# An audio tower layer on eight cores: another order of inverse denominators, output base and raw products, half of a residual added on VectorE, and routes on four row groups

### Which function is being tuned?

```python
h = tok(x)                              # 16 taps, 64 -> 64 channels
h = h + attn(layernorm(h))              # the residual that the change touches
n = layernorm(h)
def ffn(x):
    g = rmsnorm(x, ln1_w)
    q, k, v = rope(g @ wq.T), rope(g @ wk.T), g @ wv.T   # 4 heads, 2 KV heads of 16
    att = softmax(causal(q @ k.T / 4))                   # needs each row's maximum
    x = x + (att @ v) @ wo.T
    flat = rmsnorm(x, ln2_w)
    probs = softmax(flat @ router_w.T)
    weights = top2(probs), divided by their sum
    for e in range(8):
        out += weights[:, e] * ((silu(flat @ w1[e].T) * (flat @ w3[e].T)) @ w2[e].T)
    return x + out
return h + ffn(n)
```

### What was edited?

- `carry_h` is done for bank 1 alone. For bank 0, the first product of `linear_out` starts the bank, and VectorE adds `cent1` to it in PSUM afterwards (`resid_added`); ScalarE's square of that half waits for the addition.
- The raw product 1 takes banks 4 and 5 and waits for the second half of q, no more for the last keys; raw product 2 takes banks 2 and 3. The job `("mean", 1)` comes ahead of `("rows", 0)`, and `("raw", 4)` behind it. ScalarE copies the means ahead of the first maxima.
- `carry_x2(0)` comes ahead of the denominators 1 and 2. `mean_square(0)` comes right behind the carries, and `output_base` behind the last mean square. On ScalarE `square(0)`, `log_ms(0)` and `inverse_root(0)` come behind the inverse denominators, ahead of `square(1)`.
- The weights are written four times, once for each group of 32 partitions after their transposition (16 rows of weights, 16 of zeros), so that the route of expert pair k multiplies rows 32k to 32k+31. The transposition has 128 columns of weights in place of 16; GpSimd zeroes the tile early.

The declarations of two semaphores are left out.

```diff
@@ -91,8 +91,8 @@
         exact = {name: exact_t[:, at] for name, at in columns(EXACT_COLS).items()}
-        sel_t = sb("sel_t", [2 * NE, NE // 2, 128], f32r)
-        sel_in_t = sb("sel_in_t", [2 * NE, NE // 2, 128], bf16)
+        sel_t = sb("sel_t", [128, 128], f32r)
+        sel_in_t = sb("sel_in_t", [128, 128], bf16)
         w1_t, w3_t = (sb(n, [128, BLOCKS // 2, 128]) for n in ("w1_t", "w3_t"))
@@ -160,8 +160,8 @@
         UPS = (0, 1, 4, 5, 6, 7, 10, 11, 2, 3, 8, 9)
-        weight_parts = sb("weight_parts", [128, TILES, 2, NE], f32r)
-        weights_t = sb("weights_t", [2 * NE, USED], f32r)
+        weight_parts = sb("weight_parts", [128, TILES, NE // 2, 32], f32r)
+        weights_t = sb("weights_t", [128, USED], f32r)
         route_sb = sb("route_sb", [128, USED])
@@ -239,10 +239,10 @@
-        JOBS = [("raw", 0), ("raw", 1), ("raw", 2), ("raw", 3), ("raw", 4), ("rows", 0), ("mean", 1), ("score", 0), ("raw", 5),
+        JOBS = [("raw", 0), ("raw", 1), ("raw", 2), ("raw", 3), ("mean", 1), ("rows", 0), ("raw", 4), ("score", 0), ("raw", 5),
                 ("rows", 1), ("score", 1), ("raw", 6), ("raw", 7), ("score", 2), ("rows", 2), ("score", 3), ("value", 0),
                 ("score", 4), ("rows", 3), ("score", 5), ("value", 1), ("score", 6), ("score", 7)]
-        RAW_BANK = (0, 2, 4, 0, 2, 0, 2, 1)
+        RAW_BANK = (0, 4, 2, 0, 2, 0, 2, 1)
@@ -315,7 +315,7 @@
             sp.dma_start(exact_in_t[:].bitcast(f32), exact_c).then_inc(exact_in, 16)
-            sp.dma_start(sel_in_t[:].rearrange("p k c -> p (k c)").bitcast(f32), sel_c).then_inc(sel_in, 16)
+            sp.dma_start(sel_in_t[:].bitcast(f32), sel_c).then_inc(sel_in, 16)
             sp.dma_start(attn_t[:], attn_c).then_inc(attn_in, 16)
@@ -339,6 +339,7 @@
             nc.gpsimd.tensor_copy(exact_t[:], exact_in_t[:]).then_inc(exact_ready, 1)
+            nc.gpsimd.memset(weight_parts[:].bitcast(f32), 0.0).then_inc(parts_zeroed, 1)
             pool.wait_ge(sel_in, 16)
@@ -429,7 +430,7 @@
             for n in range(2):
-                act.wait_ge(lin_done, n + 1)
+                act.wait_ge(*((lin_done, 2) if n else (resid_added, 1)))
                 nc.scalar.activation(sq2[:, half(n)], bank(n)[:, 0:HALF], ACT.Square).then_inc(sq2_ready, 1)
@@ -495,9 +496,9 @@
-            max_rows(0)
             act.wait_ge(mean_done, 1)
             nc.scalar.activation(mean_rows[:], bank(7)[:, 0:W], ACT.Copy).then_inc(mean_ready, 1)
+            max_rows(0)
@@ -511,13 +512,13 @@
             log_den(2)
-            square(0)
             inverse_den(1)
             inverse_den(2)
+            square(0)
+            log_ms(0)
+            inverse_root(0)
             square(1)
             square(2)
-            log_ms(0)
-            inverse_root(0)
             log_ms(1)
@@ -532,7 +533,7 @@
                     act.wait_ge(weights_t_done, 1)
-                    nc.scalar.activation(weights_t[:], bank(LOGIT_BANK)[0:2 * NE, 0:USED], ACT.Copy).then_inc(weights_t_ready, 1)
+                    nc.scalar.activation(weights_t[:], bank(LOGIT_BANK)[:, 0:USED], ACT.Copy).then_inc(weights_t_ready, 1)
             act.wait_ge(route_done, NE // 2)
@@ -656,9 +657,16 @@
+            v.wait_ge(lin_done, 1)
+            nc.vector.tensor_tensor(bank(0)[:, 0:HALF], bank(0)[:, 0:HALF], cent1[:, half(0)], ALU.add).then_inc(resid_added, 1)
             v.wait_ge(attn_in, 16)
...
                 v.wait_ge(rsn_ready, n + 1)
+                if n == 0:
+                    v.wait_ge(resid_added, 1)
                 nc.vector.scalar_tensor_tensor(out=xn2[:, half(n)], in0=bank(n)[:, 0:HALF], scalar=part["ln_w"][:, 0:1],
@@ -777,9 +785,13 @@
             nc.vector.tensor_tensor(weight[:], exps[:, 1], shares, ALU.mult).then_inc(top_step, 1)
-            nc.vector.tensor_tensor(weight_parts[:, :, 0], exps[:, 1], shares, ALU.mult).then_inc(top_step, 1)
+            v.wait_ge(parts_zeroed, 1)
+            four = [128, TILES, NE // 2, NE]
+            nc.vector.tensor_tensor(weight_parts[:, :, :, 0:NE], exps[:, 1].unsqueeze(2).broadcast_to(four),
+                                    share[:].unsqueeze(2).unsqueeze(2).broadcast_to(four), ALU.mult).then_inc(top_step, 1)
             v.wait_ge(top_step, chain[0])
-            nc.vector.tensor_tensor(weight_parts[:, :, 1], weight[:], weight_parts[:, :, 0].bitcast(f32), ALU.subtract)\
+            nc.vector.tensor_tensor(weight_parts[:, :, :, NE:2 * NE], weight[:].unsqueeze(2).broadcast_to(four),
+                                    weight_parts[:, :, :, 0:NE].bitcast(f32), ALU.subtract)\
               .then_inc(weights_ready, 1)
@@ -875,10 +887,10 @@
-            def carry_h(n):
-                pe.wait_ge(cent1_ready, n + 1)
-                nc.tensor.matmul(bank(n)[:, 0:HALF], exact["eye"].bitcast(f32), cent1[:, half(n)], start=True, stop=False)
+            def carry_h():
+                pe.wait_ge(cent1_ready, 2)
+                nc.tensor.matmul(bank(1)[:, 0:HALF], exact["eye"].bitcast(f32), cent1[:, half(1)], start=True, stop=False)
@@ -886,7 +898,8 @@
                         nc.tensor.matmul(bank(n)[SIDES[s], CHUNK * c:CHUNK * c + CHUNK], v_tok[:, PER_HALF * n + c, 0:C],
-                                         p_lin[:, PER_HALF * n + c, CHUNK * s:CHUNK * s + CHUNK], start=False, stop=False)
+                                         p_lin[:, PER_HALF * n + c, CHUNK * s:CHUNK * s + CHUNK],
+                                         start=(n == 0 and c == 0), stop=False)
                 pe.wait_ge(state_ready, n + 1)
@@ -945,8 +958,7 @@
             pe.wait_ge(exact_ready, 1)
-            carry_h(0)
-            carry_h(1)
+            carry_h()
             linear_qk(1)
@@ -997,7 +1009,7 @@
-                    pe.wait_ge(last_k_ready, 1)
+                    pe.wait_ge(q_ready, 2)
                 if n == 7:
@@ -1086,7 +1098,7 @@
-                        pe.wait_ge(raw_read, 3)
+                        pe.wait_ge(raw_read, 2)
                     if n == 1:
@@ -1142,21 +1154,18 @@
             times_v(3).then_inc(y_done, 1)
+            carry_x2(0)
             denominators(1)
             denominators(2)
-            carry_x2(0)
             project(0)
...
             carry_x2(2)
+            mean_square(0)
             pe.wait_ge(mean_ready, 1)
...
             project(2)
-            mean_square(0)
-            pe.wait_ge(base_ready, 1)
-            output_base(0)
-            output_base(1)
@@ -1166,6 +1175,9 @@
             mean_square(2)
+            pe.wait_ge(base_ready, 1)
+            output_base(0)
+            output_base(1)
             output_y(0)
@@ -1202,7 +1214,8 @@
                 wait_taken(item)
-                last = nc.tensor.matmul(bank(item_bank(item))[:, 0:USED], sel_t[:, k, :], weights_t[:], start=True, stop=True)
+                rows = slice(32 * k, 32 * k + 32)
+                last = nc.tensor.matmul(bank(item_bank(item))[:, 0:USED], sel_t[rows], weights_t[rows], start=True, stop=True)
                 last.then_inc(route_done, 1)
@@ -1235,7 +1248,7 @@
             for i in range(TILES):
-                last = nc.tensor.matmul(bank(LOGIT_BANK)[0:2 * NE, cols(i)], weight_parts[:, i].rearrange("p n e -> p (n e)"),
+                last = nc.tensor.matmul(bank(LOGIT_BANK)[:, cols(i)], weight_parts[:, i].rearrange("p k c -> p (k c)"),
                                         exact["eye"][:, 0:tokens_in(i)], start=True, stop=True)
@@ -1331,7 +1344,9 @@
         of_expert[:, e, e // 2, e % 2] = 1
-    shared["sel_c"] = _bf16(of_expert.reshape(2 * NE, -1))
+    table = np.zeros((NE // 2, 32, 2 * C), f)
+    table[:, :2 * NE] = of_expert.transpose(2, 0, 1, 3, 4).reshape(NE // 2, 2 * NE, 2 * C)
+    shared["sel_c"] = _bf16(table.reshape(128, -1))
...
     for name, key in (("w1", "L0_ffn_w1"), ("w3", "L0_ffn_w3")):
```

More of the change, by code:

```diff
@@ L195, in audio_tower @@
                              "v_tok_ready"))
-        p_done, p_masked, state_done, state_ready, lin_done, mean_done, mean_ready = (
-            sem(n) for n in ("p_done", "p_masked", "state_done", "state_ready", "lin_done", "mean_done", "mean_ready"))
+        p_done, p_masked, state_done, state_ready, lin_done, resid_added, mean_done, mean_ready = (
+            sem(n) for n in ("p_done", "p_masked", "state_done", "state_ready", "lin_done", "resid_added", "mean_done", "mean_ready"))
         cent2_ready, sq2_ready, var2_done, ln2_done, rsn_ready, rsx_ready, xn2_ready, x2_ready = (
@@ L214, in audio_tower @@
             sem(n) for n in ("sq3_ready", "ms_done", "ln3_done", "rs3_ready", "flat_ready", "base_ready"))
-        logits_done, logits_ready, tanh_ready, rest_ready, top_step, weights_ready, weights_t_done, weights_t_ready = (
-            sem(n) for n in ("logits_done", "logits_ready", "tanh_ready", "rest_ready", "top_step", "weights_ready", "weights_t_done",
+        logits_done, logits_ready, tanh_ready, rest_ready, top_step, parts_zeroed, weights_ready, weights_t_done, weights_t_ready = (
```

(1 more changed line is left out.)

### Where does the old version spend its time?

How to read it: one execution, slowest core, us unless ns; L and a number is a source line. 1 busy time by engine, 2 the same in 40 slices (tenths; PEclk the granted TensorE clock), 3 DMA queues, 4 the chain that set the end, 5 groups by cost and what they waited for, 6 DMA issues and landing times.

```text
span 71.4 us, 1504 instructions; the slowest of 8 cores (70.2 to 71.4 us)
## 1 busy us (share of the span) xinstructions
PE 65.1 (91%) x580; PEld 44.5 (62%) x580; DVE 35.8 (50%) x112; ACT 38.2 (53%) x88; POOL 11.1 (16%) x26
## 2 busy tenths in 40 slices
PE   3999999999999999896999999979999988999930
PEld 1337657767788759374476766637759735938910
DVE  4789940235524047856993903130227836767210
ACT  0977911437150597393078578653588999054000
POOL 6600015000000000000222070000000100568500
PEclk9999999999999999999999999999999999999999
DMA  0892969899200000000000000000000000000002
GB/s 1 240 136 50 246 148 248 196 301 312 111 0 0 0 9 0 0 5 0 0 0 0 0 9 0 0 0 0 0 9 0 0 0 0 0 0 0 0 0 53
DMA packets 2152, 3.71 MB, mean 52 GB/s; under 512 B 401, under 2 KB 1314, under 8 KB 2146
## 3 DMA queue, kind: packets, MB, share of 16 engines
q1 hardware_dynamic: 1778, 3.05, 16.6%
q10 hardware_dynamic: 368, 0.57, 3.1%
HBM read 3.53 MB, written 0.09 MB: 51 GB/s over the span
## 4 chain that ended last, share of the span: by engine, by line
PE 76%; DVE 11%; ACT 6%; issue 2%; DVEq 0%
PE psum L814 8%; PE psum L804 8%; PE psum L1230 5%; PE psum L1038 5%; PE psum L1055 4%; PE psum L1216 4%; PE psum L1011 3%; PE psum L827 3%; PE psum L855 2%; PE psum L846 2%; ACT q_t L464 2%; PE psum L1220 2%; PE psum L1041 2%; PE psum L867 2%; PE psum L894 2%
## 5 line engine op out<-in xcount | busy, mean ns | idle before, releaser
L694 DVE TENSOR_REDUCE neg_max<-psum 128x1 f32<-128x768 f32 (+2 forms) x8 | 7.3, 952 | 2.5 <-PE psum L1013 2.4
L507 ACT ACTIVATE probs<-psum 128x768 f32<-128x768 f32 x8 | 6.4, 811 | 2.5 <-PE psum L1041 1.6
L804 PE MATMUL psum<-idle 128*128 128x512 bf16 x13 | 5.7, 613 | 1.2 <-DVE idle L546 1.2
L814 PE MATMUL psum<-x_half,w_conv 128*64 128x192 f32 x64 | 6.3, 334 | 0.0
L1038 PE MATMUL psum<-q_t,k_t 128*128 128x256 f32 (+1 forms) x20 | 5.5, 368 | 0.0
L1011 PE MATMUL psum<-k_t,q_t 128*128 128x512 f32 (+1 forms) x16 | 4.8, 395 | 0.7 <-ACT k_t L466 0.6
L350 POOL CAST max_parts<-neg_max 128x2 bf16<-128x2 f32 (+1 forms) x4 | 0.8, 191 | 27.2 <-DVE neg_max L694 27.2
L814 PEld LDWEIGHTS psum<-x_half,w_conv 128*64 128x64 f32 x64 | 4.1, 136 | 1.1 <-issue 0.2
L748 DVE TENSOR_TENSOR hid<-psum,silu 128x368 f32<-128x368 f32 x8 | 4.0, 536 | 1.6 <-PE psum L1220 0.9
L531 ACT ACTIVATE silu<-psum 128x368 f32<-128x368 f32 x12 | 4.6, 496 | 0.0
L1198 PE MATMUL psum<-flat,w_t 64*128 64x368 f32 x24 | 4.5, 494 | 0.0
(11 more groups left out here) (167 smaller groups left out, 123.5 us busy)
## 6 DMA issues: line engine op xcount, KB each, us to landing
w_t<-in_w SPq DMA_DIRECT2D x3, 384.0 KB, 8.3
attn_t<-in_attn_c SPq DMA_DIRECT2D x1, 545.0 KB, 6.6
conv_t<-in_conv_c ACTq DMA_DIRECT2D x2, 256.0 KB, 4.1
x_half<-in_x_a SPq DMA_DIRECT2D x1, 200.0 KB, 4.8
x_half<-in_x_b SPq DMA_DIRECT2D x1, 200.0 KB, 2.5
out_t<-in_out_c SPq DMA_DIRECT2D x1, 200.0 KB, 7.0
norm_t<-in_norm_c SPq DMA_DIRECT2D x1, 196.0 KB, 2.6
decay_t<-in_decay_c SPq DMA_DIRECT2D x1, 192.0 KB, 4.3
```

The source lines that it names most:

```text
L507: nc.scalar.activation(probs[:, some, g], bank(first, first + 2).rearrange("p a t -> p (a t)")[:, 0:768], ACT.Exp).then_inc(probs_ready, 1)
L694: nc.vector.tensor_reduce(neg_max[:, i, heads[0]:heads[-1] + 1], src.rearrange("p (h t) -> p h t", t=w), AX.X, ALU.max, negate=True).then_ ...
L804: nc.tensor.matmul(bank(n), idle[:, 0:128], idle[:], start=True, stop=True)
L814: last = nc.tensor.matmul(bank(n)[SIDES[s], 0:HALF], w_conv[:, j, :], x_half[n][:, s, j:j + HALF], start=(j == 0), stop=(j == PAIRS - 1))
```

### How long did it take before?

| what | value |
|---|---|
| median of 3 runs | 73.17 us |
| the profiled execution, its own time | 73.2 us |
| its span on the slowest core | 71.4 us (all cores 70.2 to 71.4) |
| TensorE busy | 65.1 us, 91% |
| VectorE busy | 35.8 us, 50% |
| ScalarE busy | 38.2 us, 53% |
| GpSimd busy | 11.1 us, 16% |
| share of the chain that ended last | PE 76%, DVE 11%, ACT 6% |
| granted TensorE clock, by core | 0.996 to 1.0 |

### What was expected?

TensorE was taken to bound the kernel, busy 91% of the span and holding 76% of the chain. The terms 0.42 + 0.3 + 0.6 - 0.25 gave 1.07 us less, about 72.1 us, range 71.7 to 72.7.

### Faster or slower?

Faster: a run takes 1.2% less time than it did.

The changed kernel took 0.9882 of the time before, with a 95% interval of 0.9855 to 0.9909. Of 73.17 us that is 0.86 us less (0.67 to 1.06), about 72.3 us; the median of its five runs was 72.46 us. Executions in which cores showed a lower granted clock, or that took over 1.5% more than the same kernel's fastest, are in the medians and not in the ratios.

The account below looks back on a forecast made before the run.

Parts of the forecast that it names:

- the stage of the raw products: Raw products: reductions run on, first maxima come sooner; of raw product 1's 0.70 us wait, 0.3 us gained.
- The residual: Carries of the residual: one of two, 0.85 us of the chain together, goes; 0.42 us gained, VectorE's addition costing nothing.
- The output stage: Output stage: gap before the denominators filled, base products moved behind mean squares; last norm and logits 0.6 us sooner.
- The routes: Expert routes: wider weight writes and transposition push them later, four beside each other gain nothing; 0.25 us lost.
- The strongest rival of the forecast: Reordered squares, PSUM addition, raw product 4 become new waits; wider weights cost 0.3 us: 73.5 us, chance of slower 0.05.
- the three gains: The forecast savings in the residual (0.42 us), the raw products (0.3 us) and the output stage (0.6 us).

### Why the prediction came out in its range, and which of its terms were mis-sized

The measured gain, 0.86 us (0.67 to 1.06), is 0.2 us under the forecast 1.07 us and inside the forecast range, and the way was right. But none of the four terms had its measured size; errors on both sides cancelled, and that the sum came so near is in part luck. The stretches below are differences between starts of instructions, read on all eight cores of one profiled execution of each kernel; they add up to 0.82 us.

**The main cause of the gain is the stage of the raw products, forecast 0.3 us, measured 0.60 us.** The forecast read the mechanism rightly: before, TensorE idled 0.56 us for the last keys ahead of raw product 1 and VectorE stood 0.32 us ahead of its second reduction, and with the new banks and wait the reductions run on. The term was mis-sized in what follows. The forecast took off about 0.4 us for raw product 4's new wait for the third reduction. On the chip the means (0.66 us) and the transposed maxima (0.20 us) filled almost all of that wait, and the reductions came 0.9 us apart, so raw product 4 started 3.49 us after the first, with the means and the maxima already behind TensorE. Every core shows it, within 0.05 us: 5.47 us from the first raw product to the first exponential before, 4.87 after. With this part alone on the kernel before that stretch took 4.86 us and the kernel 0.41 us less (0.24 to 0.58). Most of it needs both bank and order: with the new banks and waits alone TensorE idled 0.93 us ahead of raw product 4, with the maxima and the means behind it, the stretch grew to 5.93 us and the kernel took 0.50 us more; with the new job order alone the stretch was 5.24 us and the kernel gained 0.26 us.

**The residual, forecast 0.42 us, measured 0.32 us.** One of two carries went, but the two had cost 0.85 us on the chain and the one left cost 0.52 us: halving a group of two put 0.42 us on the second, which had cost 0.33 us. The addition on VectorE (0.37 us at 22.00) ended ahead of ScalarE's copy of the state at 22.47, behind which the square stood that needs it, so it delayed nothing, as forecast. This part wasn't run alone, but the stretch from the carry to the second norm took 6.02 to 6.03 us in every kernel that has it and 6.35 to 6.36 us in every one that hasn't.

**The output stage, forecast 0.6 us, measured 0.22 us. This is the step that failed.** The forecast filled the 0.41 us gap ahead of the denominators, moved the base products (0.46 us) behind the mean squares, and said that the last norm, and the logits with it, would come 0.6 us sooner. The norm did come 0.51 us sooner: it had ended 6.20 us after the copy of y (54.09 less 47.89) and now ended 5.69 us after it (52.23 less 46.54). The logits didn't follow, because TensorE itself was late for them. The base products still stand ahead of the logits in its queue, and two new waits had entered that queue.

The forecast named the first mean square ahead of the projections and took no price for it. There it makes TensorE wait for ScalarE's square of unit 0, which now comes behind the inverse denominators. The second wait, ahead of the second mean square, the forecast didn't name. That one is not ScalarE's order: on every core ScalarE stood idle for 0.19 to 0.20 us until TensorE's own projection of unit 1, late by the first mean square, released its square. The square was then 0.29 us of the chain. Before the change the first mean square and the base products had stood between the projections and the second mean square; both had been moved away, and only the projection of unit 2 was left there.

Of what the earlier carry had closed, 0.05 us was left at the idle product, which stands ahead of the logits and whose result nobody reads. The other 0.17 us came from the logits, which no longer waited for the norm (0.82 us for their products before, 0.65 after). Two runs show it. With the new order of the output stage alone the kernel gained 0.24 us. With the changed kernel's first mean square put back behind the projections and the three squares ahead of the first logarithm, TensorE was 0.54 us earlier at the idle product, no square stood on the chain there, and the kernel took 0.9816 (0.9802 to 0.9829) of the time before, against 0.9882. In that kernel the stage gained 0.76 us, more than the forecast 0.6: from the copy of y to VectorE's first look at the logits it took 6.67 us before and 5.91 us there. No run put back the base products alone, or the orders on TensorE and ScalarE apart, so how much of the second wait the moved base products would have covered stays open.

**The routes, forecast a loss of 0.25 us, measured 0.35 us.** The forecast put each write of the weight parts at 0.25 us for 0.18, and so left about 0.1 us of the 0.25 for the wider transposition. The writes cost 0.15 us, as reckoned (0.18 us each before, 0.25 and 0.26 after, two in a row). The transposition was undersized: 0.34 us on the chain before, 0.54 after. Both push gates 10 and 11 and the routes behind them. Four routes beside each other return nothing, since VectorE waits for the first alone, and that takes 0.43 us either way. With the old routes on the changed kernel both stretches, to the transposition and from it to the first up product, were as before, 3.43 and 2.32 us against 3.58 and 2.52. That kernel took 0.9817 (0.9783 to 0.985) of the time before, a ratio from three of its six executions, so the stretches show the cost better than the time does.

**The strongest rival of the forecast**, new waits in the in-order queues that eat the three gains, was half right: they ate most of the gain of the output stage. In the raw products they appear only when the job order isn't changed with the banks.

### What carries over to other kernels?

A wait that is closed at the head of an in-order queue is a gain only if what stands next there is ready: price each moved instruction by its own release, on both engines, and by the wait that it had covered where it stood, as with the mean square here. When a buffer assignment moves a wait from one product to a later one, put work whose inputs are ready ahead of that later one in the same change. Row groups side by side brought the start of the last of four products forward here and left the first at 0.43 us; VectorE waited for the first, so what the wider operands cost was lost. The Trainium skill, Perfetto Trace Analysis, section Optimization Strategy, advises to look for the gaps of the bounding engine and the semaphore that ends each; the gaps of 0.56 and 0.41 us here were such, and most of what the second gave came back as two new waits.

### What did the runs show that had not been expected?

- A product's time on the chain was not fixed: one carry took 0.52 us where two took 0.85, and the first mean square 0.47 us behind its wait and 0.21 us in an unbroken run of products, with it put back behind the projections. Why is not shown.
- VectorE's reductions of 128x768 took 0.96 us when one stood alone, and 2.67 us for three, 0.89 us each, when they ran back to back.
- The transposition with 128 weight columns took 0.54 us for three products where that with 16 took 0.34 us, with the same 128 columns streamed. TensorE's three weight loads for it took 0.41 us where they took 0.17 us.
- From the first up product to the last copy, every core of every profiled kernel took 8.17 us (8.16 to 8.17), and from the carry to the last copy the cores of one kernel differed by at most 0.06 us, while the time at which cores reached the carry of the residual differed by up to 1.3 us within one execution (17.09 to 18.40 us in the changed kernel with the old routes). In these executions the slowest core is one that began late, not one that worked slower.
